# Transposing the normalised rows behind three of four score groups in a transformer block

**Profile.** One profiled execution on the slowest core, in us unless ns is written; L12 is line 12 of the kernel. 1 busy time (PEld: TensorE's weight loads), 2 busy tenths in 40 slices (PEclk: granted clock), 3 DMA queues, 4 the chain that ended last, 5 costly groups with the idle time before them and its releaser, 6 DMA issues.

```text
span 2531.8 us, 57965 instructions
## 1 busy us (share of the span) xinstructions
PE 2353.8 (93%) x17012; PEld 2170.2 (86%) x17013; DVE 1736.1 (69%) x4372; ACT 1111.6 (44%) x2462; POOL 1396.2 (55%) x1500
## 2 busy tenths in 40 slices
PE   7899999999999999999999999999999999999955
PEld 6799989898888888998889898898888898899944
DVE  7766677666776677766786667866677666776643
ACT  3444454344444354344444345344454344444423
POOL 5322233556656565556656557555665556555557
PEclk9999999999999999999999999999999999999965
DMA  5311112333333323333333323333323333233346
GB/s 167 107 59 54 58 53 69 77 81 89 72 84 84 79 78 83 76 85 85 74 81 90 78 80 85 78 81 86 89 67 87 81 80 86 63 73 73 69 86 114
DMA packets 181113, 205.08 MB, mean 81 GB/s; under 512 B 18665, under 2 KB 158185, under 8 KB 180945
## 3 DMA queue, kind: packets, MB, share of 16 engines
q1 hardware_dynamic: 101392, 104.66, 14.8%
q0 software_dynamic: 36672, 50.09, 11.9%
q10 hardware_dynamic: 42880, 48.25, 5.5%
HBM read 124.67 MB, written 78.27 MB: 80 GB/s over the span
## 4 chain that ended last, share of the span: by engine, by line
PE 50%; DVE 17%; issue 15%; DMA 9%; POOL 5%; ACT 2%; DVEq 1%; POOLq 0%; ACTq 0%; SPq 0%
PE S L1408 22%; PE O L1501 15%; DMA out_rows<-zd,perm 7%; PE W L1487 5%; PE M L1408 3%; DVE zc L936 2%; POOL out_rows L552 2%; PE M L1416 2%; DVE ptl L1009 2%; DMA out_rows<-v_stage,perm_all 2%; DVE r L966 2%; DVE zd L1198 1%; POOL zd L542 1%; PE S L1559 1%; PE S L1581 1%
## 5 line engine op out<-in xcount | busy, mean ns | idle before, releaser
L1501 PE MATMUL O<-vh,pth 128*128 128x256 f32 x2048 | 585.6, 286 | 0.8 <-DVE ptl L1009 0.8
L1501 PE MATMUL O<-vh,ptl 128*128 128x256 f32 x2048 | 576.6, 282 | 0.0
L1501 PE MATMUL O<-vl,pth 128*128 128x256 f32 x2048 | 575.2, 281 | 0.0
L714 ACT ACTIVATE pth<-W 128x512 fp32r<-128x512 f32 x512 | 287.1, 597 | 625.3 <-DVE zc L936 327.7
L1009 DVE TENSOR_TENSOR ptl<-W,pth 128x512 fp32r<-128x512 f32 x512 | 334.9, 683 | 196.3 <-ACT pth L714 196.3
L998 DVE TENSOR_REDUCE bank_max<-S 128x1 f32<-128x512 f32 x512 | 346.5, 685 | 145.1 <-PE S L1408 141.3
L1408 PE MATMUL S<-kh,qh 128*128 128x512 f32 x1024 | 425.1, 415 | 4.2 <-POOL ql L491 3.0
L706 ACT ACTIVATE prob<-S,neg_max 128x512 f32<-128x512 f32 x512 | 344.8, 687 | 158.8 <-DVE neg_max L1004 147.0
L1408 PE MATMUL S<-kl,qh 128*128 128x512 f32 x1024 | 406.3, 397 | 0.0
L1408 PE MATMUL S<-kh,ql 128*128 128x512 f32 x1024 | 405.9, 396 | 0.0
L1501 PEld LDWEIGHTS O<-vh,pth 128*128 128x128 f32 x2048 | 386.1, 189 | 8.2 <-DVE ptl L1009 2.0
(11 more groups left out here) (259 smaller groups left out, 4884.1 us busy)
## 6 DMA issues: line engine op xcount, KB each, us to landing
zd<-in_expert_b SPq DMA_DIRECT2D x162, 128.0 KB, 3.0
q_in<-q_rotated SPq DMA_DIRECT2D x64, 256.0 KB
x<-in_x SPq DMA_DIRECT2D x64, 256.0 KB, 3.1
out_rows<-x ACTq DMA_DIRECT2D x64, 256.0 KB
z_rows<-zc ACTq DMA_DIRECT2D x64, 256.0 KB
xa<-in_x SPq DMA_DIRECT2D x61, 256.0 KB
q_rotated<-q_rot ACTq DMA_DIRECT2D x56, 256.0 KB, 5.5
cs<-cos_table SPq DMA_DIRECT2D x61, 128.0 KB, 3.7
```

The lines of the kernel that those rows point to most:

```text
L714: act.activation(pth[:, k % 2, :], W[k % 2][:, :], ACT.Copy).then_inc(p_high, 1)
L1501: last = pe.matmul(O[:, 0:DIM], l_[:, k % 2, js], r_[:, t, :], start=(k == 0 and j == 0 and l_ is pth and r_ is vh), stop=(k == KB - 1 and ...
```

**Timings so far.**

| | before |
|---|---|
| median of 3 runs | 2532.16 us (2528.92 to 2532.39) |
| profiled execution, span | 2531.8 us |
| TensorE matmuls busy | 2353.8 us, 93% |
| VectorE busy | 1736.1 us, 69% |
| GpSimd busy | 1396.2 us, 55% |
| ScalarE busy | 1111.6 us, 44% |
| TensorE busy from 600 to 2200 us | 1522.12 us of 1600 |

**Computes.**

```python
h = _layernorm(x, axis=-1) * (1 + ca) + sa
x = x + ga * attention(h)              # softmax(rot(h wq) rot(h wk)^T / 16) (h wv) wo
h = _layernorm(x, axis=-1) * (1 + cb) + sb
# feed-forward: the router picks one of 8 experts for each row
hid = relu(h @ w1 + b1)
top = argmax(softmax(hid @ w2 + b2))
x = x + gb * (h @ expert_W[top] + expert_b[top])
```

**Change tried.**

`turn_c` moves behind the third score group (k = 2) of the second half, in every step that has attention work (`g.B`). With strand A the four groups were k = 0 to 3 behind the turn, and one of them is left behind it; without strand A, in the last batch, groups 2 and 3 were behind it and group 3 is left. The one turn after the last step stays where it was. No other engine's program changes, and TensorE does the same instructions.

```diff
@@ step(g) of TensorE
                     turn_prob(g, 0, 2)
                     weigh(g, 0, 1)
                     turn_prob(g, 0, 3)
-                if g.C:
+                if g.C and not g.B:
                     turn_c(g)
                 if g.B:
                     for k in range(0 if g.A else 2, KB):
                         score_second(g, k)
+                        if g.C and k == 2:
+                            turn_c(g)
                         if g.D and len(e) < TRIPLE - 1:
                             e.append(expert_number(g, len(e)))
                 if g.C and g.A:
                     router_hidden(g.nC)
```

**Predicted.** TensorE was taken to set the pace where the change acts. Its terms, +24 us over 42 steps, +18 over 13 others and -9 for softmax, came to +33 us: 2565 us, range 2545 to 2582.

**After the run.** The edit cost 2.2% of the run time.

With the turn behind three score groups the kernel takes 2587.5 us (2585.64 to 2590.69), against 2532.27 us for the kernel before: a ratio of 1.0222, 95% interval 1.0209 to 1.0234, 55 us slower. The profiled execution has a span of 2588.9 us against 2531.8, 57.1 us more.

A forecast was written before the change was run, and what follows sets the result against it.

The forecast's parts named there:

- the wait for the rows would vanish: TensorE's stop ahead of the turn, for VectorE's normalised rows: 55.7 us between 600 and 2200 us, about 1.4 a step, gone.
- the router would wait about 1.9 us a step: At the router's hidden product: one score group no longer covers the 3.75 us chain behind the turn, so TensorE waits 1.9 us.
- The two waits together: Router wait less rows wait: 80 less 56, +24 us over 42 steps, and about +18 us over 13 other steps.
- The last batch, which was to pay little: Steps of the last batch: the first weighing stands ahead of the router there, so little is paid; no size given.
- softmax would give back 9 us: TensorE's stops for softmax: scores end 1.4 us earlier against their turn, freeing most of 10.8 us, about -9 us.
- TensorE's own work neither grows nor shrinks: TensorE's busy time over the kernel: unchanged, only a wait moves; no time was added for it.
- The strongest way to the other side: Chain under 3.75 us or TensorE stopping elsewhere anyway; router wait near 1.0 us, about 2515 us; faster was given 0.07.

**Why the prediction was right about the direction and too low.**

**The main cause.** The change traded one stop of TensorE for a longer one. Before the change TensorE stood 69.2 us for the normalised rows; after it 7.0 us are left of that, but the router's hidden product, whose input passes through ScalarE and GpSimd after the turn, now waits for it 106.5 us in all instead of 2.2. Two runs show it: with GpSimd's link taken out of that chain the changed order took 2497.9 us, about 90 us less than with it, and the stop at the router was 25.6 us; with the group behind the turn computed twice TensorE filled the stop with work and the time did not rise (2575.2 us).

**That the wait for the rows would vanish: right.** 62.2 us were won. It would have been a real gain: with only one group ahead of the turn, and TensorE's register loads moved away from it, the kernel took 2502.0 us, 27 us less than the 2529.0 us of the kernel before.

**That the router would wait about 1.9 us a step: right.** The chain from the start of the turn to the end of the low part, read before the change off the turn of another tile as 3.75 us, is 3.75 us after the change too (169.26 to 173.01), and the stop at the router is 1.8 us in most steps. The two waits together were put at 24 us for the 42 steps between 600 and 2200 us and 18 us for the 13 others ahead of the last batch, 42 us in all; measured, 104.3 less 62.2 are 42.1. That the sum fits to a tenth is luck, as 21.9 us of it (77.6 less 55.7) lie between 600 and 2200 us and 20.2 us outside. More than half of the loss, 30.7 of 57.1 us, lies in the first two batches: TensorE had stood only 7.8 us for the rows there, now stands 27.3 us at the router, and six of the 13 drops of the clock told of below fall into them. The last batch, which was to pay little, got seven new stops of 0.4 us at the router and took 5.7 us longer.

**That softmax would give back 9 us: wrong, it gave 3.** The step took the 10.8 us of stops for the probabilities, between 600 and 2200 us, to stand behind the scores that the change lets end earlier, those of the second half. Only four of the eight did, 3.3 us together, and these four are gone. The other four, 7.4 us, stood ahead of the first half's probabilities, whose scores are computed at the end of the step before, where the change moves nothing; 7.6 us of such stops are there after it. A wait that a view sums by line has several places in a loop; the timeline tells which.

**That TensorE's own work neither grows nor shrinks: wrong in time, though not in instructions.** The prediction put this term at nothing; TensorE was busy 17.5 us longer. The greater part is the clock: granted at 1.00 most of the time, it fell to 0.50 in 13 places instead of 4, and each such place lacks 1.70 us of full clock, so nine more are 15 us at most, an estimate. Eleven of the 13 came within 1.6 us behind a router stop of 1.8 us or more; the other 52 router stops, 44 of them as long, were not followed by one. With the group behind the turn computed twice, so that the stops shrank to 29.8 us in all, four drops were left and the kernel took 2575.2 us, 10 to 12 us less than without that work. With GpSimd's link taken out of the chain four drops were left too, and TensorE was busy 12.5 us less, in the same order with as many matmuls. The 5.0 us that this kernel is still busy above the kernel before are not the clock's; the router's product, which in the commonest kind of step takes 0.81 us instead of 0.71 where it had to wait, would account for most of them, and no run asked that by itself. The Trainium skill, in "TensorE: Matmul & The Clock Gate", under "What's actually happening", names two states of the clock, 1.2 and 2.4 GHz, and says that they are set by how busy the engine has recently been; the trace agrees with the first, as its records of the granted clock hold 1.00 and 0.50 and nothing else, and the two kernels with shorter stops at the router, with four drops for 13, fit the second. These two misses, 6 us of softmax and 17.5 us of busy time, are what lies between 2565 us and the 2587.5 us measured, to 1 us, which is also why the range, whose top was 2582 us, was too low.

**The strongest way to the other side** was a chain behind the turn of less than 3.75 us, for which 2515 us was named. The chain was not shorter by itself; made shorter by its last link, it did bring the kernel below the time before, to 2497.9 us. The condition was the right one, and the trace before the change had answered it already: 3.75 us.

**What an earlier turn showed.** With one group ahead of the turn and three behind it, the three were expected to cover the chain, and the kernel to take 2470 to 2488 us; it took 2516.2 us. First, two register loads of TensorE, which cost nothing that shows where the turn stood elsewhere, showed up as about 0.8 us a step at the turn and behind it; with the loads moved two groups on, the time from the start of the turn to the next group fell from 0.86 to 0.40 us and the kernel took 2502.0 us. Second, that kernel then stood 13.5 us at the router: the chain is 5.02 us when the turn follows directly on the rows, because ScalarE has two other operations to do first, and 3.75 us when the turn comes so late that these are done.

**What to carry to other kernels.**

Moving a producer behind other work wins the wait ahead of it and takes away cover from everything that hangs on it: write down the chain behind it and the work left between it and its consumer, and compare these two before the gain is counted. The Trainium skill, in "Perfetto Trace Analysis", under "Optimization Strategy", says to find the gaps of the engine that matters, the instruction each one waits for, and how that could start sooner or finish faster; the trace agrees that this decides here, with a stop of 106.5 us that fell to 25.6 when the chain lost its last link. A chain's length must be read where it will run, as the same chain took 3.75 us or 5.02 us by what its engines had still to do. A longer stop of TensorE is to be priced with some loss of clock behind it: here 10 to 15 us beside the 104 us of the stops themselves.

**What the runs showed of the hardware that was not expected.**

- Stops of TensorE of about 1.8 us, in an engine otherwise busy 92% of the time, were now and then followed by a stretch at half the clock: 11 of 63 router stops, with 1.70 us of full clock lacking in each. Work that fills the stop, even useless work, made the kernel 10 to 12 us faster.
- A load of a value into a TensorE register is not free everywhere: next to a turn the time from its start to the following matmul's grew from 0.40 to 0.86 us, and the profile named no engine for it ("issue", 11.1 us in 40 places, with the rest inside busy time). How long one load takes by itself was not measured.
